# A fused two-layer decoder on eight cores: products that read all 128 rows, masks in the scores' type

### What does this kernel compute?

```python
# first layer, attention
scores = jnp.einsum('bhqd,bhkd->bhqk', q, k) * scale            # q, k after rotation, 512 x 512 per head
causal = jnp.arange(seq_len)[None, :] > jnp.arange(seq_len)[:, None]
scores = jnp.where(causal[None, None], -jnp.inf, scores)
attn = jax.nn.softmax(scores, axis=-1)
out = jnp.einsum('bhqk,bhkd->bhqd', attn, v)
# second layer, selective scan with 16 states: B and C are one row per state,
# shared by all 512 inner features; state = decay * state + dt * u * B;  y = sum over states of state * C
```

### What does the change do?

The selecting columns, the shift rows and the rows of B and C are read over all 128 partitions; what lies below row 64 is zeroed once with memsets (one on VectorE, two on GpSimd), and the waits count them. The identity and the mask used for masking become fp32r tiles in place of bf16 ones; the mask is loaded into `summed`, which is not yet in use, and converted from there.

```diff
@@
-    sp.dma_start(k.mask[:], d["mask"]).then_inc(k.mask_in, 16)
+    sp.dma_start(k.summed[:, 0, 0:P], d["mask"]).then_inc(k.mask_in, 16)
@@ scores
-            done = nc.tensor.matmul(k.psum[:, bank, at + qt * P:at + (qt + 1) * P], k.ident_b[:], k.mask_b[:],
+            done = nc.tensor.matmul(k.psum[:, bank, at + qt * P:at + (qt + 1) * P], k.ident_r[:], k.mask_r[:],
                                     start=False, stop=True)
@@ turned_scores
-            done = nc.tensor.matmul(out, k.s_sel_r[0:DT_ROW, j:j + 1].broadcast_to([DT_ROW, P]),
-                                    k.r_shift[0:DT_ROW, job % 2, tokens], start=False, stop=kt < 2 * phase(job))
+            done = nc.tensor.matmul(out, k.s_sel_r[:, j:j + 1].broadcast_to([P, P]),
+                                    k.r_shift[:, job % 2, tokens], start=False, stop=kt < 2 * phase(job))
             if kt >= 2 * phase(job):
-                done = nc.tensor.matmul(out[:, 0:P], k.mask_b[:], k.ident_b[:], start=False, stop=True)
+                done = nc.tensor.matmul(out[:, 0:P], k.mask_r[:], k.ident_r[:], start=False, stop=True)
@@ first_tensor
             if n == 0:
-                pe.wait_ge(k.s_sel_ok, 1)
+                pe.wait_ge(k.s_sel_ok, 2)
+                pe.wait_ge(k.r_blank_ok, 3)
@@ first_vector
         if n == -1:
+            nc.vector.memset(k.s_sel_r[DT_ROW:P, :].bitcast(F32), 0.0).then_inc(k.s_sel_ok, 1)
@@ first_gpsimd
     nc.gpsimd.memset(k.r_halves[:].bitcast(F32), 0.0).then_inc(k.r_blank_ok, 1)
+    nc.gpsimd.memset(k.r_shift[:].bitcast(F32), 0.0).then_inc(k.r_blank_ok, 1)
     nc.gpsimd.memset(k.r_ones[:], 1.0).then_inc(k.r_blank_ok, 1)
@@ state_rows
-                                       k.s_sel_r[0:DT_ROW, row:row + 1].broadcast_to([DT_ROW, P]),
-                                       k.s_bc[0:DT_ROW, first:], start=True, stop=True), (what, n))
+                                       k.s_sel_r[:, row:row + 1].broadcast_to([P, P]),
+                                       k.s_bc[:, first:], start=True, stop=True), (what, n))
@@ scan_tensor
-    pe.wait_ge(k.s_sel_ok, 1)
+    pe.wait_ge(k.s_sel_ok, 2)
+    pe.wait_ge(k.s_blank_ok, 1)
@@ scan_scalar
+    act.wait_ge(k.s_blank_ok, 1)
     nc.scalar.copy(k.s_bc[0:DT_ROW, :], plan.psum("proj")[0:DT_ROW, :]).then_inc(k.s_hi_ok, 1)
@@ scan_gpsimd
+    pool.wait_ge(k.r_weighed_ok, GROUPS_ALL)
+    nc.gpsimd.memset(k.s_bc[:].bitcast(F32), 0.0).then_inc(k.s_blank_ok, 1)
@@ build
-        k.ident_b = keep("ident_b", [P, P], BF16)
-        k.mask = keep("mask", [P, P], F32)
-        k.mask_b = keep("mask_b", [P, P], BF16)
+        k.ident_r = keep("ident_r", [P, P], F32R)
+        k.mask_r = keep("mask_r", [P, P], F32R)
@@
-            nc.vector.tensor_copy(k.ident_b[:], k.ident[:]).then_inc(k.consts_made, 1)
+            nc.vector.tensor_copy(k.ident_r[:], k.ident[:]).then_inc(k.consts_made, 1)
@@
-            nc.gpsimd.tensor_copy(k.mask_b[:], k.mask[:]).then_inc(k.consts_made, 1)
+            nc.gpsimd.tensor_copy(k.mask_r[:], k.summed[:, 0, 0:P]).then_inc(k.consts_made, 1)
```

More of the change, by code:

```diff
@@ L624, in first_tensor @@
             if n == 1:
-                pe.wait_ge(k.r_blank_ok, 2)
+                pe.wait_ge(k.r_blank_ok, 3)
                 plan.wait_released(pe, ("turn", NT - 1, 1, 2))
@@ L1094, in scan_plan @@
     (k.s_w_in_in, k.s_ctx_in, k.s_small_in, k.s_a_log_in, k.s_sel_in, k.s_w_proj_in, k.s_w_dt_in, k.s_pads_ok,
-     k.s_sel_ok, k.s_a_exp_ok, k.s_a_ok, k.s_cut_ok, k.s_log_cut_ok, k.s_low_ok, k.s_over_ok, k.s_abs_ok,
+     k.s_sel_ok, k.s_blank_ok, k.s_a_exp_ok, k.s_a_ok, k.s_cut_ok, k.s_log_cut_ok, k.s_low_ok, k.s_over_ok, k.s_abs_ok,
      k.s_conv_ok, k.s_u_ok, k.s_hi_ok, k.s_e_ok, k.s_ln_ok,
@@ L1099, in scan_plan @@
         "s_w_in_in", "s_ctx_in", "s_small_in", "s_a_log_in", "s_sel_in", "s_w_proj_in", "s_w_dt_in", "s_pads_ok",
-        "s_sel_ok", "s_a_exp_ok", "s_a_ok", "s_cut_ok", "s_log_cut_ok", "s_low_ok", "s_over_ok", "s_abs_ok",
+        "s_sel_ok", "s_blank_ok", "s_a_exp_ok", "s_a_ok", "s_cut_ok", "s_log_cut_ok", "s_low_ok", "s_over_ok", "s_abs_ok",
         "s_conv_ok", "s_u_ok", "s_hi_ok", "s_e_ok",
```

### Where does the old version spend its time?

One profiled execution on the slowest core, in us unless ns is written; L12 is line 12 of the kernel. 1 busy time (PEld: TensorE's weight loads), 2 busy tenths in 40 slices (PEclk: granted clock), 3 DMA queues, 4 the chain that ended last, 5 costly groups with the idle time before them and its releaser, 6 DMA issues.

```text
span 546.0 us, 7476 instructions; the slowest of 8 cores (534.5 to 546.0 us)
## 1 busy us (share of the span) xinstructions
PE 504.9 (92%) x2394; PEld 315.3 (58%) x2394; DVE 353.3 (65%) x513; ACT 226.8 (42%) x317; POOL 142.5 (26%) x134
## 2 busy tenths in 40 slices
PE   3999989999999999889699999999888997799995
PEld 2767876566556555343344444444366854599994
DVE  2755854235455403677889999999889757545553
ACT  3554431223222222146778678866122244243430
POOL 0243420000010000022534456656776004200001
PEclk9899996579999956899899999999969897899998
DMA  7500067112403344024000014000002500353601
GB/s 221 173 2 2 0 142 172 32 27 59 105 13 84 90 151 116 1 59 116 0 1 1 0 53 199 1 1 1 0 1 85 223 0 2 137 211 118 230 0 40
DMA packets 11669, 39.14 MB, mean 72 GB/s; under 512 B 2016, under 2 KB 2400, under 8 KB 10352
## 3 DMA queue, kind: packets, MB, share of 16 engines
q1 hardware_dynamic: 11632, 38.67, 23.3%
HBM read 38.14 MB, written 0.52 MB: 71 GB/s over the span
## 4 chain that ended last, share of the span: by engine, by line
PE 58%; DVE 19%; issue 10%; ACT 5%; DMA 3%; POOL 2%; SPq 1%; DVEq 1%; POOLq 0%; ACTq 0%
PE psum L109 7%; PE psum L111 7%; PE psum L110 7%; PE psum L543 6%; DVE s_state L1352 5%; PE psum L576 5%; PE psum L542 4%; DVE s_decay L1334 3%; PE psum L497 3%; DMA r_raw<-in_wqkv 3%; PE psum L441 3%; PE psum L1638 3%; DVE s_state L1341 2%; PE psum L546 2%; PE psum L505 2%
## 5 line engine op out<-in xcount | busy, mean ns | idle before, releaser
L1178 PE MATMUL psum<-f_xT,f_w 128*128 128x512 f32 x176 | 80.1, 609 | 2.2 <-ACT f_xT L1296 2.2
L138 POOL TENSOR_TENSOR var_eps<-mean_var,ln_eps 128x1 f32<-128x1 f32 x20 | 7.9, 396 | 197.6 <-DVE mean_var L131 197.5
L729 ACT ACTIVATE r_pT<-psum 128x512 f32<-128x512 f32 x40 | 23.9, 597 | 85.6 <-PE psum L546 61.1
L1178 PEld LDWEIGHTS psum<-f_xT,f_w 128*128 128x128 f32 x176 | 33.1, 193 | 42.8 <-issue 42.8
L1492 POOL TENSOR_TENSOR s_decay<-s_decay,s_u 128x1024 f32<-128x1024 f32 x16 | 34.9, 2181 | 46.4 <-DVE s_state L1352 30.6
L847 DVE TENSOR_REDUCE r_neg_max<-psum 128x2 f32<-128x768 f32 (+3 forms) x24 | 24.9, 1044 | 33.2 <-PE psum L499 33.0
L1314 ACT ACTIVATE s_decay<-s_dt,s_a 128x512 f32<-128x512 f32 x64 | 40.8, 712 | 9.9 <-DVE s_state L1352 9.8
L1352 DVE TENSOR_TENSOR_SCAN s_state<-s_decay,s_state 128x1028 f32<-128x1028 f32 x16 | 39.5, 2468 | 1.1 <-DVE s_state L1341 0.5
L542 PE MATMUL psum<-r_qs,r_ks 128*128 128x256 f32 (+1 forms) x96 | 39.1, 407 | 1.2 <-ACT r_shift L743 0.8
L543 PE MATMUL psum<-r_shift,s_sel_r 64*128 64x256 f32 (+1 forms) x96 | 39.9, 415 | 0.0
L1192 PE MATMUL psum<-f_down,f_hT 128*128 128x512 f32 x88 | 39.3, 598 | 0.0
(11 more groups left out here) (210 smaller groups left out, 1091.4 us busy)
## 6 DMA issues: line engine op xcount, KB each, us to landing
w_raw<-in_w_chunks SPq DMA_DIRECT2D x8, 1536.0 KB, 6.8
f_words<-in_f_words SPq DMA_DIRECT2D x17, 512.0 KB, 4.6
f_scales<-in_f_scales SPq DMA_DIRECT2D x17, 256.0 KB, 4.9
r_raw<-in_wqkv SPq DMA_DIRECT2D x3, 1024.0 KB, 11.1
l_raw<-in_l_w SPq DMA_DIRECT2D x4, 768.0 KB, 6.6
x<-in_x SPq DMA_DIRECT2D x4, 256.0 KB, 5.6
r_wo<-in_wout SPq DMA_DIRECT2D x1, 1024.0 KB, 15.2
l_wo<-in_l_wo SPq DMA_DIRECT2D x1, 1024.0 KB, 6.8
```

Of the source, the lines that this page charges most:

```text
L1178: done = nc.tensor.matmul(plan.psum((what, t)), k.f_w[:, col:col + P], k.f_xT[:, c, :], start=c == 0, stop=c == NE - 1)
```

### How long did it take before?

| what | before |
|---|---|
| median of 3 runs (lowest to highest) | 549.54 us (544.22 to 556.06) |
| the profiled execution's own time | 547.84 us |
| its span (slowest core, core 6) | 546.0 us |
| spans of the eight cores | 534.5 to 546.0 us |
| mean granted TensorE clock, by core | 0.916 to 0.945 |
| TensorE products busy, core 6 | 504.9 us (92%), 2394 products |
| TensorE weight loads busy | 315.3 us (58%) |
| VectorE / ScalarE / GpSimd busy | 353.3 / 226.8 / 142.5 us |

### What was predicted before the run?

The prediction took TensorE to bound the kernel in the first layer's attention. From 549.5 us it added 33 us for masks and took off 5.5 us for the clock, giving 577 us, range 556 to 594.

### What happened to the run time?

Faster: a run takes 7.5% less time than it did.

| what | before | after |
|---|---|---|
| median of 4 runs (lowest to highest) | 552.8 us (544.22 to 557.47) | 509.21 us (505.24 to 515.58) |
| ratio, 95% interval | | 0.9246, 0.9136 to 0.9357 |
| the profiled execution's own time | 547.84 us | 505.34 us |
| its span, slowest core | 546.0 us (core 6) | 503.4 us (core 7) |
| mean granted TensorE clock, by core | 0.916 to 0.945 | 0.952 to 0.979 |

The account below looks back on a forecast made before the run.

Parts of the forecast that it names:

- TensorE bounds the attention: First layer's attention, 80 to 215 us: TensorE busy 133.7 of 135 us, so anything added to its stream lengthens the kernel.
- Reading 128 rows costs nothing that I can find: Halved groups: a product over 64 rows holds TensorE 0.26 us, one over 128 rows 0.23 us; no added cost.
- the masks cost 33 us: Attention masks in the scores' type: 13 us more for turned scores, 20 us for scores proper, at full clock.
- the 64 turned masks: Masks of the turned scores in the attention: each 0.21 us more in the scores' type, 13 us together.
- The 20 us of the plain scores: Scores proper, as many masks: each pair of wide product and mask 0.31 us more, 20 us together.
- At most 21 us come back from the clock: Attention: 0.4 of 54 us at the lower clock could return, 21 us; a quarter counted on, 5 to 6 us.
- The strongest other side, 529 us: Attention: full clock returns, new masks load beside neighbours, only the 21 us count; chance of any faster result 0.07.

### Why was the prediction wrong?

The forecast was 577 us, 5% slower, with a chance of 0.80 for slower. The kernel went from 552.8 to 509.21 us.

**The main cause.** TensorE, the bound of the attention, had been loading most weights with nothing to hide them: the shift product over 64 rows stood between products over 128 rows, and a load of 0.19 us did not run under a product with other rows than its own. Before, the load of either product started together with that product; after, it starts under the product ahead. With all products over 128 rows the step from one product of 256 columns to the next fell from 0.31 to 0.12 us, and the shift product over 128 rows alone, without the other parts of the change, brought 552.73 to 508.57 us. With the rows left as they were and only the order changed, so that two 64-row products stand side by side, those two took 0.43 us, where two products of alternating rows took 0.62. Of the 41.7 us that the attention lost (median of the cores, 124.3 to 82.65), about 27 are these steps at full clock and the other 15 are the clock. This is an estimate: the eight cores before differ in their time at the lower clock, 28.5 us more of it went with 11.6 us more of length, 0.41 us each, and with all of it taken off the attention before would last 109.3 us. The rows agree with the 27: 32 masked heads of 256 columns went from 0.64 to 0.35 us, 32 masked ones of 128 columns from 0.53 to 0.34, 32 unmasked ones from 0.62 to 0.23, which sums to 28 us.

Point by point:

- *TensorE bounds the attention, and what changes in its stream changes the end.* Right: averaged over the eight cores the attention became 42.1 us shorter and the span 39.5 us. It was the one premise that held in full.
- *Reading 128 rows costs nothing that I can find, as the steps are 0.26 and 0.23 us.* Here the prediction failed. The reading was true and the question wrong. I compared the step that follows a 64-row product with the step that follows a 128-row one, and both of them contained the same unhidden load, because each had a neighbour of the other kind. It could not show what either costs among its own kind, which is 0.11 to 0.12 us. The Trainium skill says in "TensorE: Matmul & The Clock Gate", LDWEIGHTS, that a load's time goes by its columns and not by its contraction rows. The trace agrees, 0.18 us for 64 rows and 0.19 for 128; but how long a load takes does not say whether it is hidden.
- *A 128-column product in the scores' type, behind another, takes 0.25 us, so the masks cost 33 us.* This followed from the step above, and fell with it. After, such a product steps at 0.11 us. Even with the 64-row products kept, the fp32r masks alone cost only about 6 us at full clock (the attention goes from 109.3 to 115.5 us, estimates both; with the fall of the clock the kernel took 576.78 us against 552.73). That is about 0.1 us for each of the 64 turned masks (a masked head 0.74 us in place of 0.64), where I had 0.21. The 20 us of the plain scores did not come at all: there all neighbours have 128 rows, and a pair of 128 columns takes 0.22 us, 0.03 more than before, where I had 0.50. I had also put this pair down 64 times, though only 16 of the 64 score products have 128 columns.
- *At most 21 us come back from the clock, 0.4 of what passes at the lower level; I count on a quarter.* The factor was near what the eight cores before give (0.41), but no row stood behind it. The share was wrong: the granted clock went to 1.00 in the whole stretch on all eight cores, and about 15 us came back at the median core, 21 on the slowest.
- *The strongest other side, 529 us, full clock and masks that load beside their neighbours.* Its direction and both its conditions came true. It still lacked the hidden loads of all the other products, which were the largest term.

The row that would have told me stood in the trace of before, in another layer. In its last feed-forward, products of the same type, all over 128 rows, follow each other like this at full clock:

```profile
500.06 0.28 PE L109 MATMUL psum<-w_xl,w_hi 128*128 128x256 f32 x1
500.18 0.28 PE L110 MATMUL psum<-w_xh,w_lo 128*128 128x256 f32 x1
500.30 0.28 PE L111 MATMUL psum<-w_xh,w_hi 128*128 128x256 f32 x1
```

That is 0.12 us for 256 columns, against 0.31 us for the same shape in the attention. A difference of 0.19 us between two places, as long as a weight load, asked for a cause; the only thing that sets the places apart in these rows is the 64 in the attention's shift product.

What stays open: why the clock rose. With the shift product put first in every second head, the kernel has the same rows and types as before, and the attention's time at the lower clock fell to about 6 to 17 us from about 24 to 52. So a change of order alone, which made the stream closer, is enough for most of the rise. Whether the fuller rows did part of the rest was not tried. Nor was the scan's part run by itself; since the shift product alone accounts for the gain, and the time behind the attention did not fall, the scan's part brought nothing that can be seen.

### What carries over to other kernels?

Where TensorE is the bound, compare the step between starts with what the same shape does elsewhere in the same trace; a surplus as long as a weight load points to a load that is not hidden, and the rows of the loads show whether each starts with its own product or with the one ahead. If products over different numbers of contraction rows alternate, pad the short ones to the same rows with zeros, or, where that can't be, put those of one kind side by side. A step measured next to a neighbour of another kind is the price of the pair and must not be used as the price of the instruction. This was measured for fp32r products over 64 and 128 rows; other types and other numbers of rows were not tried.

### What did the runs show of the hardware?

- A weight load ran under the product ahead of it when both used the same contraction rows (128 behind 128, 0.11 to 0.12 us a step; 64 behind 64, loads 0.11 us apart) and did not when the fp32r product ahead used others (0.31 us a step at 256 columns). The Trainium skill, "TensorE: Matmul & The Clock Gate", Part 3, says that LDWEIGHTS overlaps with running products only when their row groups differ. Here it is nearly the reverse for products that share rows in part, and the measurement decides.
- Behind a bf16 mask the next product started 0.04 us later, whether the shift product ahead of the mask had 64 rows or 128. Behind an fp32r mask that stood beside a 64-row product it started 0.16 to 0.17 us later. Between neighbours over 128 rows the two masks differ little: 0.36 and 0.35 us for a head of 256 columns, 0.30 and 0.34 us for one of 128.
- TensorE stood at 1.2 GHz for tens of microseconds while it was busy all the time. On core 6 before:

```profile
86.00:116.00 30.00, 30.00 (x159) 18.03 (x158) 7.50 (x10) 5.88 (x11) 0.39 (x2) 0.50 0.30 70
```

The kernel with every second head's products turned round had far less of it, and the kernels with the shift products over 128 rows (that part alone, or the whole change) none in the attention. A busy share of 100% in such a row says only that some product was under way, not that the engine got the full clock. The Trainium skill, "TensorE: Matmul & The Clock Gate", Part 1, ties the clock to how busy TensorE has been. In this row the profile shows a product under way for all 30 us and half the clock, so its busy share did not tell the clock.
